# A recommendation tower on one core: another share and load order for the last tile's label slabs, and single waits and more banks for the first tile

### What is the reference?

```python
mask = jnp.sign(jnp.sum(jnp.abs(x), axis=2))[..., None]
q1 = _attn_pool(x, mask, w1, b1, w2)       # exp scores, softmax over 50 fields, weighted sum
q2 = _attn_pool(x, mask, w3, b3, w4)
h = jnp.concatenate([q1, q2], axis=1) @ w5 + b5
f6 = h @ w6 + b6
iu, ju = jnp.triu_indices(E, k=1)          # E = 300
g = (v @ v.T)[iu, ju]
cross = h[:, iu] * h[:, ju] * g
f7 = cross @ w7 + b7
out8 = jnp.concatenate([f6, f7], axis=1) @ w8 + b8
z = jnp.einsum('bu,bku->bk', out8, label_embedding)      # 200 labels of each sample
...
h = jnp.concatenate([z, dense_ctx], axis=1)
h = jnp.maximum(h @ W_top1 + b_top1, 0.0)
h = jnp.maximum(h @ W_top2 + b_top2, 0.0)
y = h @ W_top3
```

### What does the change do?

Last tile: three more slots for slabs, in buffers that the last units no longer need; GpSimd multiplies nine slabs, chosen by a small simulation when the program is built; the slabs behind the first thirteen are loaded into the slot that this simulation says is free next. First tile: each of the last five gathers has its own semaphore, the fine fills go through three PSUM banks in turn, and TensorE does a few matmuls whose result nobody reads.

```diff
-def gathers(t):
-
-    return 16 * FG * (t // 2 + 1)
+def gathers(t, j=0):
+
+    alone = t % 2 == 0 and j == NFG - 1
+    return 16 * FG * (t // 2 + 1 - alone)
...
-BY_POOL = [(TILES - 1) * SLABS + s for s in range(1, SLABS, 3)]
+EXTRA_SLOTS = 3
+READY = END_SLOTS + EXTRA_SLOTS
+LAST = (TILES - 1) * SLABS
+POOL_SLABS = 9
+ROW_TIME, POOL_TIME, SUM_TIME, LOAD_TIME, LAND_TIME = 31, 53, 35, 29, 20
+
+
+def share_last_tile():
+
+
+    landed = [0] * (END_SLOTS + 1) + [20, 50]
+    dve, pool, act, loads = 5, 6, 0, 50
+    by_pool, refilled, free = [], {}, []
+    for s in range(SLABS):
+        while len(landed) <= s:
+            at, held = min(free)
+            free.remove((at, held))
+            loads = max(loads, at) + LOAD_TIME
+            refilled[LAST + len(landed)] = LAST + held
+            landed.append(loads + LAND_TIME)
+        if len(by_pool) < POOL_SLABS and pool <= dve:
+            pool = max(pool, landed[s]) + POOL_TIME
+            act = max(act, pool) + SUM_TIME
+            by_pool.append(LAST + s)
+            free.append((act, s))
+        else:
+            dve = max(dve, landed[s]) + ROW_TIME
+            free.append((dve, s))
+    return by_pool, refilled
+
+
+BY_POOL, REFILLED = share_last_tile()
...
 def slab_slot(n):
 
+    if n in REFILLED:
+        slot, loads = slab_slot(REFILLED[n])
+        return slot, loads + 1
+    if n >= LAST + END_SLOTS:
+        return END_SLOTS + n - LAST - END_SLOTS, 1
...
+def order_last_loads(loads):
+
+
+    extra = [("slab", LAST + END_SLOTS + n) for n in range(EXTRA_SLOTS)]
+    loads = [load for load in loads if load not in extra]
+    loads.insert(loads.index(("w7", TOTAL - 1)) + 1, extra[0])
+    loads.insert(loads.index(("slab", LAST + END_SLOTS - 2)), extra[1])
+    loads.insert(loads.index(("slab", LAST + END_SLOTS - 1)) + 1, extra[2])
+    return loads
+
+
+LOADS = order_last_loads(LOADS)
+PAIR_USED = max(u for u in range(TOTAL) if u % W7_RING == 2) + 1
+FREE_FINE = max(u for u in range(TOTAL) if phase_of(u)[0] == 2) + 1
...
-            return x[:, (slot - SLOTS) * SLAB:(slot - SLOTS + 1) * SLAB, :]
+            if slot < END_SLOTS:
+                return x[:, (slot - SLOTS) * SLAB:(slot - SLOTS + 1) * SLAB, :]
+            spare = (fine[:].rearrange("p s m b -> p (s m b)")[:, 0:0 + SLAB * EMB],
+                     w7_sb[:].rearrange("p u e -> p (u e)")[:, FINE * EMB:FINE * EMB + SLAB * EMB],
+                     prod[:].rearrange("p r m b -> p (r m b)")[:, 0:SLAB * EMB])[slot - END_SLOTS]
+            return spare.rearrange("p (k e) -> p k e", e=EMB)
...
+        def fill_bank(u, n):
+
+            return (misc[:], acc[:, 1, :], acc[:, 2, :])[n % 3 if u == 0 else 0]
...
+                elif n == LAST + END_SLOTS:
+                    sp.wait_ge(cross_ready, FREE_FINE)
+                elif n == LAST + END_SLOTS + 1:
+                    sp.wait_ge(unit_used, PAIR_USED)
+                elif n == LAST + END_SLOTS + 2:
+                    sp.wait_ge(unit_used, TOTAL)
                 else:
-                    held = n - SLOTS if n < SWITCH else n - END_SLOTS
+                    held = n - SLOTS if n < SWITCH else REFILLED.get(n, n - END_SLOTS)
...
-                ).then_inc(gathered[t % 2][n // FG], 16)
+                ).then_inc(landed_alone[n % FG] if t == 0 and n // FG == NFG - 1 else gathered[t % 2][n // FG], 16)
...
             def dots(t, half):
-                dve.wait_ge(gathered[t % 2][half], gathers(t))
+                alone = t == 0 and half == NFG - 1
+                if not alone:
+                    dve.wait_ge(gathered[t % 2][half], gathers(t, half))
                 for i in range(HALF):
                     n, head = (half * HALF + i) // 2, i % 2
+                    if alone and head == 0:
+                        dve.wait_ge(landed_alone[n % FG], 16)
...
-                after_copies()
+                if name == "fill" and of == 0:
+
+                    pe.wait_ge(copied, steps.copied)
+                    if n >= 3:
+                        pe.wait_ge(fine_ready, n - 2)
+                else:
+                    after_copies()
...
+            def unread(times, bank):
+                for _ in range(times):
+                    pe.matmul(bank, ident[0:EC, :], w68[0:EC, 0, 0:2 * P], start=True, stop=True)
+
+            spare = coarse[:, 1, 2 * P:4 * P]
+            unread(2, misc[:, 0:2 * P])
             for name, of, n in HEAD_BURSTS:
                 if (name, n) == ("fill", 1):
                     turn_coarse(0)
                 burst(name, of, n, 0)
+                unread({"qt": 2, "h": 2}.get(name, 0), spare)
+            unread(3, acc[:, 0, 0:2 * P])
...
             def sum_abs(t, n):
-                act.wait_ge(gathered[t % 2][n // FG], gathers(t))
+                if t == 0 and n // FG == NFG - 1:
+                    act.wait_ge(landed_alone[n % FG], 16)
+                else:
+                    act.wait_ge(gathered[t % 2][n // FG], gathers(t, n // FG))
```

More of the change, by code:

```diff
@@ L499, in dlrm_tower @@
         gathered = [[sem(f"gathered{parity}_{j}") for j in range(NFG)] for parity in range(2)]
+        landed_alone = [sem(f"landed_alone{i}") for i in range(FG)]
         abs_done = sem("abs_done")
@@ L522, in dlrm_tower @@
         out8_ready = sem("out8_ready")
-        slab_loaded = [sem(f"slab_loaded{i}") for i in range(END_SLOTS)]
+        slab_loaded = [sem(f"slab_loaded{i}") for i in range(READY)]
         y_stored = sem("y_stored")
@@ L631, in load_ids @@
                     for j in range(NFG):
-                        pool.wait_ge(gathered[t % 2][j], gathers(t - IDS_RING))
+                        pool.wait_ge(gathered[t % 2][j], gathers(t - IDS_RING, j))
+                    if t == IDS_RING:
+                        for i in range(FG):
+                            pool.wait_ge(landed_alone[i], 16)
                 pool.dma_start(ids_sb[:, t % IDS_RING, :], ids[t * P:(t + 1) * P, :]).then_inc(ids_loaded, 16)
@@ L665, in _ @@
                 for j in range(NFG):
-                    pool.wait_ge(gathered[t % 2][j], gathers(t))
+                    pool.wait_ge(gathered[t % 2][j], gathers(t, j))
             pool.wait_ge(out8_ready, TILES)
@@ L946, in turn_fine @@
                     for t in active(u):
-                        dst = misc[0:rows, (m % 2 * 2 + t % 2) * P:(m % 2 * 2 + t % 2 + 1) * P]
+                        dst = fill_bank(u, n)[0:rows, (m % 2 * 2 + t % 2) * P:(m % 2 * 2 + t % 2 + 1) * P]
                         if phase < 2:
@@ L1200, in copy_fine @@
                 ms = range(2 * n, min(2 * n + 2, shifts_of(u)))
-                made = misc[0:rows, 0:len(ms) * 2 * P].rearrange("p (m b) -> p m b", b=2 * P)
+                made = fill_bank(u, n)[0:rows, 0:len(ms) * 2 * P].rearrange("p (m b) -> p m b", b=2 * P)
                 at, sets = (0, folded_sets) if folded(u) else (first_set(u), fine_sets)
```

### Where does the old version spend its time?

The page is one execution under the profiler, slowest core; times in us unless marked ns, Lnnn a source line. Parts: engine busy times, 40 slices in busy tenths (PEclk is TensorE's granted clock), DMA queues, the critical chain, the costliest instruction groups (busy, mean ns, idle before and its releaser), DMA issues.

```text
span 1833.3 us, 25723 instructions
## 1 busy us (share of the span) xinstructions
PE 1686.3 (92%) x6972; PEld 1244.5 (68%) x6972; DVE 1661.9 (91%) x5847; ACT 1011.6 (55%) x3167; POOL 570.6 (31%) x419
## 2 busy tenths in 40 slices
PE   2888999999999999999999999999998999997754
PEld 1555667777767777777777777777775777775533
DVE  5988979989999889999999999899999788967777
ACT  3776693674466643466654664446753444354535
POOL 7778807828300135500077018600000000000044
PEclk8899999999999999999999999999999999999977
DMA  8388846847988689889868766998749999989987
GB/s 277 108 275 307 308 164 229 323 164 289 381 303 319 235 334 349 342 342 351 297 224 333 279 250 202 377 418 320 255 138 376 420 413 369 416 311 419 418 324 292
DMA packets 98222, 561.69 MB, mean 306 GB/s; under 512 B 16799, under 2 KB 17158, under 8 KB 72478
## 3 DMA queue, kind: packets, MB, share of 16 engines
q1 hardware_dynamic: 77917, 498.35, 70.5%
q0 software_dynamic: 19424, 61.65, 10.6%
q10 hardware_dynamic: 736, 0.05, 0.0%
HBM read 559.98 MB, written 0.00 MB: 305 GB/s over the span
## 4 chain that ended last, share of the span: by engine, by line
PE 42%; DVE 34%; DMA 10%; issue 6%; POOL 5%; ACT 2%; SPq 0%; DVEq 0%; POOLq 0%; ACTq 0%
PE acc L1132 37%; DVE qa L744 13%; DVE junk L700 12%; DVE prod L854 8%; DMA w_sb<-in_w 7%; POOL x L639 3%; DMA lab<-in_labels 2%; POOL lab L639 2%; ACT waste L1275 1%; PE coarse L938 1%; PE acc L985 1%; PE misc L950 1%; PE acc L988 1%; ACT prod L1380 1%; PE acc L970 1%
## 5 line engine op out<-in xcount | busy, mean ns | idle before, releaser
L1132 PE MATMUL acc<-w_sb,prod 128*128 128x300 f32 (+2 forms) x5648 | 1511.5, 421 | 59.8 <-DMA w_sb<-in_w 35.8
L1132 PEld LDWEIGHTS acc<-w_sb,prod 128*128 128x128 f32 (+2 forms) x5648 | 1052.8, 192 | 424.1 <-issue 48.6
L1380 ACT ACTIVATE prod<-prod,g_all 128x256 f32<-128x256 f32 (+4 forms) x1615 | 675.1, 470 | 475.9 <-DVE prod L854 471.2
L639 POOL DMA_INDIRECT x<-in_tbl,ids_sb x368 | 488.4, 1327 | 644.7 <-DVE qa L744 534.2
L854 DVE TENSOR_TENSOR prod<-fine,coarse 128x1280 f32<-128x1280 f32 (+3 forms) x320 | 419.5, 1316 | 93.1 <-PE coarse L938 72.3
L700 DVE SCALAR_TENSOR_TENSOR junk<-lab,heads 128x300 bf16<-128x300 f32 x1208 | 477.7, 462 | 10.9 <-DMA lab<-in_labels 9.6
L700 DVE SCALAR_TENSOR_TENSOR junk<-x,heads 128x300 bf16<-128x300 f32 x1128 | 445.4, 462 | 24.0 <-DMA x<-in_tbl,ids_sb 22.0
L744 DVE SCALAR_TENSOR_TENSOR qa<-x,ex,qa 128x300 f32<-128x300 f32 x612 | 275.7, 526 | 0.1
L674 POOL TENSOR_TENSOR x<-x,out 128x2400 f32<-128x2400 f32 x5 | 26.2, 5254 | 592.8 <-ACT out L1235 583.7
L1275 ACT ACTIVATE waste<-x 128x300 bf16<-128x300 f32 x368 | 161.7, 440 | 26.2 <-DMA x<-in_tbl,ids_sb 24.5
L1203 ACT ACTIVATE fine<-misc 128x512 f32<-128x512 f32 (+3 forms) x70 | 37.5, 535 | 116.9 <-PE misc L950 88.4
(11 more groups left out here) (123 smaller groups left out, 571.0 us busy)
## 6 DMA issues: line engine op xcount, KB each, us to landing
w_sb<-in_w SPq DMA_DIRECT2D x320, 750.0 KB, 6.7
lab<-in_labels SPq DMA_DIRECT2D x146, 1200.0 KB, 9.0
x<-in_labels SPq DMA_DIRECT2D x54, 1200.0 KB, 10.7
x<-in_tbl,ids_sb POOLq DMA_INDIRECT x368, 5.5
w_sb<-in_w SPq DMA_DIRECT2D x5, 450.0 KB, 3.3
prod<-in_v_i SPq DMA_DIRECT2D x1, 710.0 KB, 4.4
prod<-in_v_j SPq DMA_DIRECT2D x1, 710.0 KB, 5.8
w_sb<-in_w SPq DMA_DIRECT2D x1, 703.1 KB
```

Source lines behind the costliest of these rows:

```text
L639: pool.indirect_dma_start(out=row_of(t, n), out_offset=None, in_=tables[n], in_offset=bass.IndirectOffsetOnAxis(ap=ids_sb[:, t % IDS_RING, ...
L1132: last = pe.matmul(acc[:, t % 3, 0:EMB], prod[0:rows, u % RING, m, t % 2 * P:(t % 2 + 1) * P], w7_sb[0:rows, u % W7_RING, m * EMB:(m + 1) ...
L1380: act.activation(chunk, chunk, ACT.Copy, scale=g_all[0:rows, pair:pair + 1]).then_inc(chunk_ready, 1)
```

### How long did it take before?

| | |
|---|---|
| time, median of 3 runs | 1833.36 us (1830.81 to 1834.02) |
| profiled execution: its time, its span | 1835.06 us, 1833.3 us |
| busy share of the span: TensorE, VectorE, ScalarE, GpSimd | 92%, 91%, 55%, 31% |
| idle time of the `w7` matmuls, put down to the weights' DMA, 1600 us to the end | 24.2 us |
| DMA busy share, 1725 to 1750, 1750 to 1775, 1775 to 1800 us | 1.01, 0.72, 0.88 |
| VectorE busy, 1775 to 1800 us | 25.00 us |
| `out8` of the last tile written by ScalarE | 1767.28 us, takes 0.43 us |
| GpSimd's wait for a slab in the `lab` slots, 1740 to 1834 us | 2.5 us, once |
| last tile: turning of the last half of the scores begins | 1826.45 us |
| ScalarE's waits for gathers, 50 to 250 us | 0.3 us, once |
| VectorE's waits for gathers, 50 to 250 us | 2.8 us, five times, longest 1.2 us |
| gathers of tile 1 on GpSimd, 66 to 133 us, in the chain of waits | 0.95 us each, 0.30 us apart, most of them |
| last gather of tile 1 in the chain of waits | lands at 138.09 us, VectorE goes on at 138.11 us |

### What was expected?

TensorE sets the pace in the middle, untouched; at the end VectorE plus queued matmuls bound it. The last tile's 4.8 us (5.7 at best) and 0.3 us at the start gave 1828.3 us, range 1825.8 to 1831.4.

### What happened to the run time?

Change in run time: -0.5%.

The kernel takes 1823.77 us, median of 5 runs (1822.03 to 1827.58), beside 1833.36 us before (1830.81 to 1834.02, 5 runs). The ratio is 0.995 with a 95% interval of 0.9938 to 0.9961: by the ratio 9.2 us faster, between 7.1 and 11.4 us.

A forecast was written before the change was run, and what follows sets the result against it.

The forecast's parts named there:

- when VectorE ends in the kernel before: Last tile: VectorE's seventeen slabs need 52.6 us and it finishes at 1823.4 us, with 3.1 us of waits for label slabs.
- What comes behind VectorE: Kernel's end: TensorE still works off 2.93 us of queued warm-up matmuls after VectorE before turning the last scores.
- The discount: Last tile: 5.7 us at best, counted as 4.8 us because a late load or slower last sum eats some.
- sixteen slabs without waits end at 1817.8 us: Last tile: VectorE, one slab fewer, does sixteen slabs of 3.09 us from 1768.3 us, ending at 1817.8 us.
- GpSimd ends its nine slabs at 1815.1 us: Last tile: nine GpSimd slabs of 5.25 us, 47.3 us, begun at 1767.8 us without waiting, end at 1815.1 us.
- ScalarE's last sum: Last tile: ScalarE's last eight sums add 3.5 us after GpSimd, ending at 1818.6 us.
- the added loads do not lengthen TensorE's waits for weights: Last tile: the three added loads queue behind the last weights, so TensorE's waits for weights don't grow.
- The way to slower that was named: Last tile: GpSimd's slab waits stay with nine slabs, its sums end at 1830.2 us, kernel about 1837 us; slower 0.07.
- The first tile: Kernel's start: counted 0.3 us; ScalarE waited only 0.3 us for gathers, and VectorE still waits for tile 1's last gather.

### Why was the prediction wrong: the end was misread, the mechanism was not?

The main cause of the gain is the last tile. VectorE and GpSimd share the last tile's label slabs (1.2 MB each). With ten slots (buffers) used in turn they waited for slabs that were loaded late, because the slot whose turn it was had not come free; three more slots and a load order by what comes free next took these waits away, and only then was a ninth slab on GpSimd worth having. The last tile's change alone made the kernel 7.2 us faster (ratio 0.9961, 0.9948 to 0.9973) of 9.2 us for the whole change; the first tile's change alone gave the other 2.0 us. Slots and order without the ninth slab gave 3.7 us; the ninth slab with ten slots used in turn made the kernel 2.4 us slower (ratio 1.0013, 1.0004 to 1.0021), with VectorE's waits up from 4.6 to 10.5 us.

**The step that failed: when VectorE ends in the kernel before.** The prediction let VectorE finish the last tile at 1823.4 us with 3.1 us of waits, because the chain of waits goes over from VectorE to TensorE's queued warm-up matmuls, whose result nobody reads, at that point. But each of these matmuls waits for one of VectorE's last 24 rows, so the chain had changed engines near the start of the last slab of eight rows. VectorE's own timeline shows its last row ending at 1826.1 us. The waits were 4.64 us, three of them: a row of 1.6 us for slabs in other slots, beside the 3.1 us, was not added. So VectorE had 3.1 us for the slab and 4.64 us to gain, not 3.1 + 2.4; these 7.7 us and a start 0.5 us earlier make up most of the 8.5 us by which its end moved (1826.1 to 1817.6 us).

**What comes behind VectorE was wrong too, the other way.** The prediction carried over 2.93 us of warm-up matmuls between VectorE's last row and the point where TensorE turns (transposes) the last scores. They are no work behind VectorE, but ran beside its last rows. In the kernel before there were 0.4 us between the two (1826.1 to 1826.45 us): with VectorE waiting among its last rows, TensorE kept up. In the kernel after VectorE does not wait, the 48 warm-up instructions take 10.81 us without a pause, 0.45 us for each of the 24 rows against VectorE's 0.39 us a row, and they end 1.6 us behind the last row (1817.6 to 1819.16 us). So 7.3 of VectorE's 8.5 us arrive; the forecast was a turning at 1820.7 us and a gain of 5.7 us there.

**The discount failed.** From 5.7 us the prediction went down to 4.8 us for a late load or a slow last sum. The trace after has no wait for a label slab, and TensorE's own matmuls, not ScalarE's sums, come last before the turning; the last sum ends 0.6 us before it.

**How the 4.1 us come together** by which the gain (9.2 us) exceeds the forecast (5.1 us): the misread end is 1.6 us (7.3 against 5.7 us, in the traces, with the 0.5 us of an earlier start), the discount 0.9 us, and the first tile, below, 1.7 us (2.0 measured alone, against 0.3). The timed gains have intervals of some 2 us either way, so the parts are sizes and no proof of a sum.

**What held.** The forecast that sixteen slabs without waits end at 1817.8 us: they end at 1817.6 us. The forecast that GpSimd ends its nine slabs at 1815.1 us: it ends at 1814.6 us, without a pause, and ScalarE's last sum ends at 1818.55 us, forecast at 1818.6 us. And the forecast that the added loads do not lengthen TensorE's waits for weights: from 1600 us on the `w7` matmuls wait 24.3 us for them, 24.2 us before. VectorE's 3.1 us for a slab do not change while GpSimd multiplies beside it all the time. The Trainium skill, page "SBUF — State Buffer", section "SBUF: two separate sides", has the two engines block one another where a VectorE operation has two inputs in SBUF; these rows have one there and one in PSUM, and the trace does not contradict the page, as VectorE's rows keep their 0.46 us. No run here shows the blocking itself.

**The way to slower that was named** (GpSimd's waits for slabs stay, nine slabs make it too late, and the kernel takes about 1837 us) did not happen in the whole change, because the slots came with it. With nine slabs on the ten slots of before GpSimd does wait 10.0 us and the kernel took 1837.90 us, but that the numbers lie so close is luck: the stage ends there with VectorE, which waits 10.5 us and ends its last row at 1830.2 us, and GpSimd's sums end 0.6 us earlier. Besides, the 1837 us were a position in the span; the time of an execution is some 1.8 us more than its span.

**The first tile** was counted with 0.3 us. Its change alone made the kernel 2.0 us faster (ratio 0.9989, 0.998 to 0.9997), so that term was too small as well. With that change alone TensorE begins the large matmuls 2.8 us earlier in the trace (98.1 instead of 100.9 us), but VectorE waits for tile 1's last gather in either kernel, and there 0.7 us are left, which is what the gather came earlier by itself. Of the three parts the single waits moved nothing in the trace (the matmuls of `h` begin at 90.56 and 90.50 us). TensorE worked through the added matmuls whose result nobody reads where it idled 1.03 and 0.85 us before, and its granted clock was 1.00, the level of 2.4 GHz, from 84 to 105 us in both profiled executions with the first tile's change; in the six without it the mean there was 0.76 to 0.84, so a part of that stretch ran at the level of 1.2 GHz. The Trainium skill, page "TensorE: Matmul & The Clock Gate", section "What's actually happening", has the clock throttled unless activity releases it; the trace agrees. Where the clock fell differed: the matmuls of `h` took 4.48 us in four of the six and 2.79 us, as with the change, in the other two. Whether these matmuls or the fills through three banks hold the clock, no run separates. How the timed runs keep about 2 us when the trace keeps 0.7 us stays open: the interval begins at 0.6 us, no run took the three parts of the first tile apart, and in the two traces with the last tile's change tile 1's `h` begins at 220.6 us with the first tile's change and at 220.0 us without it.

**Between slots and order** the runs do not settle on one as the cause. With nine slabs on GpSimd, thirteen slots in turn made the kernel 5.3 us faster than before (0.9971, 0.9959 to 0.9983), ten slots in the free order 3.8 us (0.9979, 0.9968 to 0.999), and both together 7.2 us; the intervals overlap, and the three are told apart by the waits of VectorE (1.4, 5.0 and 0 us) rather than by the times. By the length of the last stage, one trace each (52.0, 55.8 and 51.7 us, 61.4 us with neither), the slots bring almost everything; what the order adds to them, 0.3 us, is less than two traces of one and the same last tile differ by (58.5 and 59.1 us). The busy share of the DMA engines shows the two at work in different stretches: from 1750 to 1775 and from 1775 to 1800 us it was 0.71 and 0.72 with neither, 1.02 and 0.78 with the slots, 0.75 and 0.96 with the order, 1.01 and 0.98 with both. Which slabs GpSimd takes changed along with their number, and no run tested that choice by itself.

### What carries over to other kernels?

Where a chain of waits passes to another engine, look up the first engine's own last instruction and all of its waits before you take the passing as its end: an engine that follows row by row enters the chain early. Work moved off an engine that waits for loads buys nothing while the buffers set the loads; here it cost 2.4 us, and with more buffers the same move gave 3.5 us more (7.2 instead of 3.7). An idle share of the DMA engines (0.28 from 1750 to 1775 us before, none after) beside engines that wait for data pointed to missing buffers here. The Trainium skill, page "Perfetto Trace Analysis", section "Optimization Strategy", says that the same gap repeating on the engine that should be saturated can mean too little room for the next tile; the trace agrees, as VectorE's three waits (4.64 us) were gone with three more slots and the free order.

### What was not expected?

Matmuls whose only purpose is to keep TensorE busy were themselves the last thing before the turning of the scores: 10.81 us of them, to 1.6 us beyond VectorE's last row, where they had ended 0.3 us beyond it before. And the last tile started at 1767.3 to 1771.7 us in profiled executions that share their program up to there or nearly so; a single span is no measure for a change of a few us at the end.
